# Attention in six groups a head instead of ten, with the values read back from device memory

**Trace summary.** One profiled execution on the slowest core, in us unless ns is written; L12 is line 12 of the kernel. 1 busy time (PEld: TensorE's weight loads), 2 busy tenths in 40 slices (PEclk: granted clock), 3 DMA queues, 4 the chain that ended last, 5 costly groups with the idle time before them and its releaser, 6 DMA issues. The chain is left out here.

```text
span 4003.4 us, 46449 instructions
## 1 busy us (share of the span) xinstructions
PE 3816.8 (95%) x16606; PEld 2390.6 (60%) x16606; DVE 2032.4 (51%) x4278; ACT 1427.0 (36%) x2612; POOL 108.8 (3%) x114
## 2 busy tenths in 40 slices
PE   5799989999999999999999999979969999999998
PEld 2577764555555555555555555437757777777775
DVE  4444438666666666766666676615532122221221
ACT  0111112555555555555555555534411110111111
POOL 0000000000000000000000000000000000000000
PEclk8899987999999999999999999989989999999999
DMA  5233231222112121121212212036654343444342
GB/s 169 86 107 105 93 120 38 65 51 57 40 47 65 44 64 39 47 65 44 65 32 55 63 45 65 4 118 206 214 192 129 124 131 94 131 131 131 91 123 71
DMA packets 237237, 356.35 MB, mean 89 GB/s; under 512 B 117747, under 2 KB 127987, under 8 KB 223382
## 3 DMA queue, kind: packets, MB, share of 16 engines
q1 hardware_dynamic: 236814, 354.24, 29.9%
q10 hardware_dynamic: 264, 0.05, 0.0%
HBM read 243.50 MB, written 109.89 MB: 88 GB/s over the span
## 5 line engine op out<-in xcount | busy, mean ns | idle before, releaser
L1092 DVE TENSOR_REDUCE max_parts<-shared 128x1 f32<-128x512 f32 x2048 | 1253.3, 684 | 562.6 <-PE shared L964 562.6
L898 ACT ACTIVATE probs<-scoresT 128x512 f32<-128x512 f32 x2048 | 1071.2, 609 | 767.6 <-PE scoresT L944 740.2
L956 PE MATMUL av<-probs,v_stat 128*64 128x512 f32 x4096 | 949.2, 600 | 0.0
L944 PE MATMUL scoresT<-q_stack,k_stack 110*128 110x512 f32 x2048 | 759.6, 422 | 2.5 <-ACT probs L898 2.4
L964 PE MATMUL shared<-k_stack,q_stack 108*128 108x512 f32 x2048 | 712.6, 411 | 2.2 <-DVE basis_step L1080 1.9
L944 PEld LDWEIGHTS scoresT<-q_stack,k_stack 110*128 110x128 f32 x2048 | 383.6, 188 | 455.3 <-issue 258.0
L956 PEld LDWEIGHTS av<-probs,v_stat 128*64 128x64 f32 x4096 | 265.5, 136 | 485.6 <-issue 402.5
L1767 DVE CAST hid_hi<-hid 128x512 fp32r<-128x512 f32 x144 | 61.6, 427 | 793.4 <-ACT hid L1619 793.4
L964 PEld LDWEIGHTS shared<-k_stack,q_stack 108*128 108x128 f32 x2048 | 396.9, 194 | 71.8 <-DVE max_parts L1092 24.1
L1734 PE MATMUL acc<-hid_hi,w_ring 128*128 128x512 f32 x1296 | 432.8, 405 | 0.7 <-DMA w_ring<-w_lo_scratch 0.4
L1619 ACT ACTIVATE hid<-hid_ps,b_fc 128x512 f32<-128x512 f32 x144 | 99.3, 690 | 856.3 <-PE hid_ps L1671 856.3
(11 more groups left out here) (247 smaller groups left out, 2738.8 us busy)
## 6 DMA issues: line engine op xcount, KB each, us to landing
w_ring<-w_hi_scratch SPq DMA_DIRECT2D x144, 288.0 KB, 2.7
w_ring<-w_lo_scratch SPq DMA_DIRECT2D x144, 256.0 KB, 3.3
q_stack<-q_hi_scratch SPq DMA_DIRECT2D x64, 288.0 KB
k_stack<-k_hi_scratch SPq DMA_DIRECT2D x64, 288.0 KB
x_blk<-in_x SPq DMA_DIRECT2D x9, 1152.0 KB, 6.9
w_part<-in_L_cond_w_fc SPq DMA_DIRECT2D x32, 324.0 KB, 4.3
w_hi_scratch<-w_part_hi SPq DMA_DIRECT2D x32, 324.0 KB, 5.2
w_lo_scratch<-w_part_lo SPq DMA_DIRECT2D x32, 324.0 KB, 5.1
```

Of the source, the lines that this page charges most:

```text
L898: act.activation(pr[i % RING][:, x * 512:(x + 1) * 512], sc[(2 * i + x) % SCORES][:, :], ACT.Exp, scale=SCALE).then_inc(exp_done, 1)
L944: pe.matmul(sc[i % SCORES][:, :], k[u][0:STK + 2, m * P:(m + 1) * P], q[u][0:STK + 2, x * 512:(x + 1) * 512], start=True, stop=True).then_ ...
L956: last = pe.matmul(av[x * VW:(x + 1) * VW, :], vst[n % 2][:, m, :], pr[i % RING][:, x * 512:(x + 1) * 512], start=(m == 0), stop=(m == KT ...
L1092: dve.tensor_reduce(mxp[:, qt, kc:kc + 1], bk[:, :], op=ALU.max, axis=AX.X).then_inc(use_free, 1)
```

**Timings so far.**

| | us |
|---|---|
| median of 3 runs | 3997.59 (3993.93 to 4001.57) |
| the profiled execution's own time | 4005.12 |
| its span in the trace | 4003.4 |
| TensorE busy | 3816.8 (95%) |
| VectorE busy | 2032.4 (51%) |
| ScalarE busy | 1427.0 (36%) |
| GpSimd busy | 108.8 (3%) |

**Task.**

```python
qkv = (modulate(ln(x), shift_a, scale_a) @ w_qkv + b_qkv)      # q, k, v: 16 heads of 36
scores = einsum('bhnd,bhmd->bhnm', q, k) * 36 ** (-0.5)
out = einsum('bhnm,bhmd->bhnd', softmax(scores), v)
x = x + gate_a * (out @ w_proj + b_proj)
h = gelu(modulate(ln(x), shift_f, scale_f) @ w_fc1 + b_fc1, approximate=True) @ w_fc2 + b_fc2
x = x + gate_f * h
x = x + ((x @ U) @ R - x @ U) @ U.T                              # U = qr(P), R = expm(skew(cond))
```

**Change tried.**

`V_all` is gone. The q/k/v stage writes a block's values to one half of a two-block buffer and stores them to device memory in rows of tokens; in attention a DMA loads one head's values to `v_stat`, in place of GpSimd's copy. The ring of probability buffers grows from 7 to 12. A half head's slots go in groups of 5, 5 and 6 in place of 3, 3, 3, 3 and 4, so that a head has 6 groups in place of 10, and the items of a group are spread evenly between its scores. The row of maxima of the next head is now sent one group ahead of that head (`LEAD`), before two. The weight semaphores of the MLP are reduced from nine to two.

```diff
 # q/k/v
+            v_out.give(sp, "v_out")
+            vv = g["v_rows"].rearrange("(k t p) d -> k p t d", p=P, t=TPB)
...
             def iteration(it, nxt):
+                s.wait(sp, "v_ready", it * 2 * TPB + 2 * TPB)
+                sp.dma_start(vv[bass.ds(it, 1)].rearrange("a p t d -> p (a t) d"),
+                             vo[:, bass.ds(it % 2, 1), :, :].rearrange("p a t d -> p (a t) d")).then_inc(v_out["v_out"], 16)
...
+                v_out.wait(dve, "v_out", it * 16 - 16)
...
-                        dve.tensor_tensor(
-                            V[:, bass.ds((it // BPB) * H + h * (H // 2), H // 2), bass.ds((it % BPB) * TPB + t, 1), :].rearrange("p h a d -> p h (a d)"),
-                            vp[h][:, 0:HALF].rearrange("p (h d) -> p h d", d=HD),
-                            bvb[:, h, :].rearrange("p (h d) -> p h d", d=HD), ALU.add).then_inc(s["v_ready"], 1)
+                        dve.tensor_tensor(vo[:, bass.ds(it % 2, 1), t, h * HALF:(h + 1) * HALF].rearrange("p a d -> p (a d)"),
+                                          vp[h][:, 0:HALF], bvb[:, h, :], ALU.add).then_inc(s["v_ready"], 1)
 # attention
-RING = 7
-GROUPS = (3, 3, 3, 3, 4) * NQB
+RING = 12
+GROUPS = (5, 5, 6) * NQB
...
-LEAD = 2
-MAX_IN = (7, 6, 7, 5, 8, 7, 6, 5, 5, 8)
-LU_AT = {3: 0, 7: 1}
-OUT_AT = {1: 1, 6: 0}
+LEAD = 1
+MAX_IN = (10, 10, 13, 10, 9, 12)
+LU_AT = {0: 0, 3: 1}
+OUT_AT = {1: 1, 4: 0}
...
-BETWEEN = (0, 2, 0, 2, 0, 1, 1, 1)
...
+            def load_values(n):
+                if n > 1:
+                    sp.wait_ge(av_done, (n - 1) * SLOTS)
+                rows_ = g["v_rows"][(n // H) * T:(n // H + 1) * T, (n % H) * HD:(n % H + 1) * HD]
+                sp.dma_start(vst[n % 2][:, :, 0:HD], rows_.rearrange("(t p) d -> p t d", p=P)).then_inc(v_in[n % 2], 16)
...
             for n in range(NH):
                 if n:
                     store(n - 1)
+                    if n + 1 < NH:
+                        load_values(n + 1)
...
-            pool.tensor_copy(vst[0][:, :, 0:HD], V[:, 0, :, :]).then_inc(v_ready, 1)
...
-                    pool.tensor_copy(vst[(n + 1) % 2][:, :, 0:HD], V[:, n + 1, :, :]).then_inc(v_ready, 1)
...
                     if s == 0:
-                        pe.wait_ge(v_ready, V_CLEARED + n + 1)
+                        pe.wait_ge(v_in[n % 2], 16 * (n // 2 + 1))
...
             def group_scores(n, p):
                 items = agenda(n, p)
-                for x in range(2 * GROUPS[p]):
-                    for _ in range(BETWEEN[x]):
-                        if items:
-                            through_bank(*items.pop(0))
+                halves, sent = 2 * GROUPS[p], 0
+                for x in range(halves):
+                    due = -(-len(items) * x // halves)
+                    for item in items[sent:due]:
+                        through_bank(*item)
+                    sent = due
                     half_scores(n, 2 * STARTS[p] + x)
-                for item in items:
+                for item in items[sent:]:
                     through_bank(*item)
 # MLP
-        w1_in = [sem(f"w1_in{i}") for i in range(FT // W1P)]
+        w1_in = [sem(f"w1_in{i}") for i in range(W1P)]
...
+                if k >= W1P:
+                    sp.wait_ge(w1_in[k % W1P], 16 * (k // W1P))
```

More of the change, by code:

```diff
@@ L418, in qkv @@
 def qkv(nc, io, g):
-    V = g["V"]
     MOD_AFTER = {4: (0, 1), 5: (2, 3), 6: (4,)}
@@ L451, in qkv @@
         el = psum("elim_ps", [P, BLK])
+        vo = sb("value_rows", [P, 2, TPB, D])
         names = ("bias_in ones_ready stack_in bvb_mm bvb_ready x_in x_used st_ready var_ready std_ready "
@@ L457, in qkv @@
                       [f"out_{p}{i}" for p in ("hi", "lo") for i in rings], credit=16)
+        v_out = Counts(lambda n: sem("a_" + n), ["v_out"], ["v_out"], credit=32)
         w_qkv, b_qkv = io["L0_cond_w_qkv"], io["L0_cond_b_qkv"]
@@ L496, in _ @@
             s.wait(sp, "x_in", 16 * (NBLK + 1))
+            v_out.wait(sp, "v_out", 16 * NBLK)
             for out in ("out_hi", "out_lo"):
@@ L780, in attention @@
         out_st = [sem(f"out_st{u}") for u in range(2)]
+        v_in = [sem(f"v_in{u}") for u in range(2)]
         WS = sum(WIDTHS.values())
@@ L838, in _ @@
                 load_stacks(n)
+            sp.wait_ge(v_ready, V_CLEARED)
+            for n in range(2):
+                load_values(n)
             load_weights(0)
@@ L863, in _ @@
                 pool.memset(vst[u][:, :, HD:HD + 1], 1.0).then_inc(v_ready, 1)
-            pool.wait_ge(v_ready, V_CLEARED)
-            pool.tensor_copy(vst[0][:, :, 0:HD], V[:, 0, :, :]).then_inc(v_ready, 1)
             for n in range(NH):
-                if n + 1 < NH:
-                    if n:
-                        pool.wait_ge(av_done, n * SLOTS)
-                    pool.tensor_copy(vst[(n + 1) % 2][:, :, 0:HD], V[:, n + 1, :, :]).then_inc(v_ready, 1)
                 if n % 2 == 0:
@@ L1554, in load_w1 @@
                 cols = slice(k * W1P * P, (k + 1) * W1P * P)
+                if k >= W1P:
+                    sp.wait_ge(w1_in[k % W1P], 16 * (k // W1P))
                 sp.dma_start(w1l[:, :, cols].bitcast(F32), g["w1_lo"][0:full * P, cols].rearrange("(c p) n -> p c n", p=P)
-                             ).then_inc(w1_in[k], 16)
+                             ).then_inc(w1_in[k % W1P], 16)
             sp.dma_start(b1[:, :], io["L0_cond_b_fc1"].rearrange("(f p) -> p f", p=P)).then_inc(s["b1_in"], 16)
@@ L1662, in hidden @@
                 if first and f % W1P == 0:
-                    pe.wait_ge(w1_in[f // W1P], 16)
+                    pe.wait_ge(w1_in[f // W1P % W1P], 16 * (f // W1P // W1P + 1))
                 if f or not first:
@@ L1833, in program @@
             "attn_scratch": dram("attn_scratch", [B * T, D]),
+            "v_rows": dram("value_scratch", [B * T, D]),
         }
@@ L1841, in program @@
                 g[n] = basis.enter_context(nc.sbuf_tensor("basis_" + n, shape, F32))
[L1842 to L1852, removed]
+            with ExitStack() as weights:
+                for n, shape, dt in (("wqk_hi", [P, KC, 2 * D], F32R), ("wqk_lo", [P, KC, 2 * D], F32R), ("wv", [P, KC, D], F32)):
+                    g[n] = weights.enter_context(nc.sbuf_tensor(n, shape, dt))
+                setup(nc, io, g)
+                if stop == "setup":
                     return dbg(nc, g)
-                attention(nc, io, g)
+                qkv(nc, io, g)
+            if stop == "qkv":
+                return dbg(nc, g)
+            attention(nc, io, g)
         if stop == "attn":
```

**Outcome.** The kernel now needs 0.54% more time.

| | before | after |
|---|---|---|
| median | 3997.13 us (3993.93 to 4001.57, 4 runs) | 4020.60 us (4019.49 to 4021.54, 4 runs) |
| ratio | | 1.0054 (95%: 1.0041 to 1.0067) |
| span of the profiled execution | 4003.4 us | 4018.7 us |

What follows compares the result with a forecast made beforehand. TensorE was taken to bound attention. Bank waits of 2.1 to 3.1 us a head, less 1.0 us saved, came to 35 to 65 us, taken as 50: 4048 us, range 3972 to 4100.

Steps and rivals of the forecast that it cites:

- waits for shared banks: In attention groups of 9 to 13 maxima, TensorE waits for VectorE to free one of four banks: 2.1 to 3.1 us a head.
- four group cycles fewer: In attention, four fewer changes between scores and weighted sums a head give back 1.0 us, 33 us over 32 heads.
- net: Bank waits less the saved cycles: 1.1 to 2.1 us a head slower, 35 to 65 us in all, taken as 50.
- the group of nine maxima: Groups of 9 to 13 maxima were said to outlast the four banks; waits were priced only for five- and six-slot examples.
- the step that it left open: Whether a weight load (194 ns) follows each bank wait in attention, adding up to 0.2 us more each.
- The saving of a cycle: Each attention group cycle carries about 0.26 us beyond its matmuls, for the change between scores and weighted sums.
- The path of the values: Moving attention's value copies from GpSimd to a DMA takes nothing off the path, as GpSimd is hardly busy.
- The row of maxima of the next head, one group ahead: In attention, this row, now one group ahead and behind twelve reductions, may add a little; no size given.
- The other side: VectorE keeps up because exponentials slow attention's scores, so only saved cycles count: 3965 us; chance 0.23 of over 0.2% faster.
- The last head: The last head of attention, paced by ScalarE, may add a few us.

**Why the prediction had the right cause and twice the size.**

The change made the kernel 0.54% slower, 3997.1 to 4020.6 us; the prediction said slower, at 4048 us in a range of 3972 to 4100, about 50 us more, and 23 came. The main cause is the one it gave. Late in a group TensorE could send a maximum every 0.47 us, but VectorE takes one only every 0.60, and in groups of 10 to 13 maxima the four PSUM banks between them run out. With each maximum taken over 256 scores in place of 512 (halved reductions, below) and nothing else changed, a head of the changed kernel, one of the 32 pairs of batch and head, falls from 63.8 to 61.2 us, and the kernel to 3924.0. The kernel before, with the same edit, keeps its 63.2 us a head and falls only to 3980.7, by a shorter opening. The step that failed is the gain set against these waits: 1.0 us a head was predicted, 1.9 were measured.

A head, step by step (each measured figure is a difference of measured head times):

| | predicted, us a head | measured |
|---|---|---|
| waits for shared banks | +2.1 to +3.1 | +2.6 (63.8 to 61.2 with halved reductions) |
| four group cycles fewer | -1.0 | -1.4 (62.65 to 61.23: the old groups with even spread, against the new groups without bank waits) |
| even spread of the items | none | -0.5 (63.14 to 62.65, spread alone) |
| net | +1.1 to +2.1 | +0.7 |

A head before is 273 matmuls in 63.1 us in the trace, where the prediction had 269 in some 62; nothing in its sum hangs on that.

**The bank wait was sized well.** The prediction had the thirteenth item of a six-slot group ready 5.75 us after the first score and released at 6.3; in the traces it starts at 5.71 with halved reductions and at 6.31 with whole ones. Its spacing of 0.61 us for the reductions is 0.60 by their starts, which changes little. With whole reductions the scores of a group, up to the weighted sum, take 0.40 to 0.43 us longer than with halved ones in the three groups where eleven items (maxima and small ones) pass the banks, 0.61 and 0.69 in the two with thirteen (predicted: 0.3 and 0.6), and 0.02 in the group of nine maxima, which the prediction counted among those that run out but gave no price. Most of what is above 0.3 and 0.6 is the step that it left open, whether the weight load comes on top of the wait. It does by half: in the changed kernel the matmul behind a maximum that waited starts 0.34 us after it (1524.54 to 1524.88), otherwise 0.24 (1522.47 to 1522.71). This 0.10 us is lost at the end of a group; till then VectorE sets the pace. The Trainium skill, in "VectorE: DVE Perf Modes", section "The TRN2 errata — SBUF-src ops pay a fixed extra latency per instruction", prices an operation from PSUM at 120 cycles and one for each element, at 0.96 GHz: an estimate of 658 ns for 512 and 392 for 256. The traces have 682 and 424, a little more.

**The saving of a cycle was put too low.** The prediction read 0.26 us for a cycle from one old group: 4.02 us from its first score to the weighted sum, less 16 matmuls at 0.235. That stretch leaves out what the weighted sum pays itself. In the trace of the changed kernel with halved reductions, which has no bank waits, a group of 20 `av` matmuls takes 4.44 us until the next score (1540.02 to 1544.46), and one of 24 takes 5.30:

```profile
1519.29 5.37 PE L965 MATMUL av<-probs,v_stat 128*64 128x512 f32 x24
1524.59 0.50 PE L953 MATMUL scoresT<-q_stack,k_stack 110*128 110x512 f32 x1
```

So a slot is 0.86 and five of them 4.30: 0.14 is fixed. Beside it, the first score holds TensorE for 0.34 us in place of 0.24 (1534.11 to 1534.45), and the last maximum before a weighted sum for 0.33, here in the old group that the prediction read:

```profile
1527.37 0.40 PE L964 MATMUL shared<-k_stack,q_stack 108*128 108x512 f32 x1
1527.69 2.80 PE L956 MATMUL av<-probs,v_stat 128*64 128x512 f32 x12
```

With 0.10 for each of these, a cycle costs 0.34 us; head times give 1.42 / 4 = 0.36. (The later row of maxima and the larger ring of probabilities are part of that 1.42 and were not run alone; the difference of the two figures leaves them less than 0.1 us a head.) The remaining 0.06 of the 0.26 that the prediction read was no cost of a cycle but belongs to the next term: with its items spread evenly, the same group takes 3.9 us to the weighted sum in place of 4.0. The Trainium skill, "TensorEngine Tiling (Array Packing)", "Key Properties", says that a change of tiling mode drains TensorE; the weighted sums are 128 x 64 tiles between 128-column ones, so the trace agrees that such a change has a price, for which the page gives no figure. No run separates the drain from what else differs between the two kinds of matmul.

**The even spread was not counted at all.** The diff shows it, and the trace of before held its sign: of the 2048 weight loads for scores, 774 waited for an exponential, 155.6 us in all. In the changed kernel that is 17.7 us. With the items of the old groups spread evenly and nothing else changed, the kernel before drops to 3984.7 us, ratio 0.9964 (0.9951 to 0.9976), and its head by 0.49 us. So the error here is a little larger than the 0.42 us of the saving.

**What was judged right to leave out.** The path of the values, alone, is 3997.2 us, ratio 1.0000 (0.9990 to 1.0010). The row of maxima of the next head, one group ahead, does arrive late enough that a weight load waits for it (30 waits, 25.1 us), but the score matmul behind it starts 4.44 us after the `av` group (1526.54 to 1530.98), as at a boundary with no such wait (1515.58 to 1520.02). On average over the heads the difference is 0.03 us: nearly all of the wait is hidden.

**The other side, 3965 us if VectorE kept up, did not happen.** Exponentials do not hold the evenly spread scores below VectorE's pace: without bank waits, score and maximum alternate at 0.47 us a pair to the end of the group.

The sum closes as far as single executions allow. Thirty heads at 0.70 us are 21 us. The last head has no maxima between its scores. From its first score to its last weighted sum it takes 66.3 us in place of 62.2, and 66.0 with halved reductions, so this is not a wait for reductions. The prediction had allowed it "a few us", paced by ScalarE; its scores do wait more for exponentials, 15.0 us in place of 12.7, which is not all of the 4.0, and the rest was not taken apart. From the first score to the last weighted sum attention is 26.0 us longer in the two traces (2016.1 to 2042.1 us). The medians lie 23.5 us apart; the time ahead of the first reduction alone varies by some 9 us between the traces of all the kernels (594.0 to 603.5).

**What to carry to other kernels.**

A ring of buffers hides a slower consumer only for a burst of a certain length. Longer groups save changes between two kinds of work on one engine, but they lengthen the bursts that another engine must take, and the sum can turn, as it did here. Before lengthening a group, set the producer's pitch (here 0.47 us) against the consumer's spacing (0.60) and find the item at which the ring runs out (here about the ninth). Take the spacing from starts, and from a stretch in which the consumer is the limit: a mean over a stretch that the producer paces shows the producer. Price a cycle from both of its halves, and look at a reordering that comes along with the change as a term of its own: here it was worth half a microsecond a head.

**What the runs showed of the hardware that was not expected.**

A reduction of 512 elements lasts 682 ns by its record, but 64 in a row take 38.4 us, 0.60 each; one of 256 lasts 424 ns, and 64 in a row take 22.1 us, 0.34 each. So successive ones overlap by some 0.08 us: the ring is drained at the spacing, not at the duration. Going from 128-column matmuls to pairs of 64-column ones and back cost 0.34 to 0.36 us a round, 0.14 of it inside the weighted sum, where no row shows idle time. A maximum that waited for its bank held TensorE for 0.34 us in place of 0.24, and the timeline shows it as a longer matmul (0.50 us in place of 0.40), not as a gap.
